# GpSimd sums each tile of exponentials in two instructions of 512 columns instead of one of 1024

## The chip, the cores and the metric

The kernel runs on all 8 cores of one Trainium2 chip. Each core works on 2 of 16 batch elements and never speaks to another. The metric is the device time of one execution, in microseconds, of the slowest core; lower is better. One core has TensorE (PE), VectorE (DVE), ScalarE (ACT), GpSimd (POOL) and the DMA queue of SyncE (SP), each with its own instruction stream, ordered among each other by semaphores.

## What is computed

A gated block: cross-attention of 256 tokens over 1601 context rows with a relative bias, then a mixture-of-experts FFN. Cut to what matters:

```python
x = x + tanh(g_xattn) * attention(layernorm(x), ctx)     # 16 query heads, 4 key heads, D = 64
    scores = (rope(Q) @ rope(K).T) * D**-0.5 + rel_pos_bias
    attn = softmax(scores)                               # exp, and the sum of exps over 1601 keys
    out = (attn @ V) @ Wo
x = x + tanh(g_ffn) * moe(layernorm(x))                  # 8 experts, top 2, hidden 512, gelu
```

The change touches only the sum in the denominator of the softmax.

## The kernel before

Attention runs in 8 units (`UNITS`: 2 batch elements x 4 key heads). A unit has 4 query heads x 256 tokens = 1024 columns (`UC`), and 13 tiles (`KT`) of 128 keys, the last of 65. Scores stand with keys on partitions and queries on columns. Step t of unit u does, each on its engine:

- TensorE: scores of tile t+1 (L758, L763) into one of two PSUM buffers `st`, exp(tile t-1) times V (L781), and, between these, matmuls for the row maxima of the next unit (L734), rotary projections for later units, the denominator of the unit before at t = 4 (`ones` times `esum`, L797) and its output projection (L808) at t = 11, in the last unit at t = 8.
- VectorE: the bias on the scores of tiles 0 to 4 (L1070; tile 0 in two halves), the maxima for the next unit (L1045, L1048), the residual (L1092). At t = 10 and 11 of units 5 and 6, and one each at t = 4 to 7 of unit 7, it computes the low halves of FFN weights (`chunk_low`, L1124: two SBUF inputs, 512 columns). The last four of these follow in the FFN. In the last unit it also copies the gate logits (L1140, `gate_start`, at t = 7) and sums five of the tiles itself (`DVE_SUMS` = 5, 7, 9, 11, 12: L1190, L1194).
- ScalarE: E = exp(scores) (L554) into a ring of 4 buffers (`ERING`). Exp of tile n waits until tile n-4 has been multiplied with V and summed. It also makes the high halves of FFN weights (L595), which the L1124s wait for.
- GpSimd: `add` sums E into `esum[:, u % 2]`: at t = 1 tiles 0 and 1 (L432), then one tile per step (L437). Each add waits for `e_up` (exp done) and for the add before, by `sum_up`. Between the adds stand the low halves of keys and queries (L444, L451), of the context in unit 1 (L456), and the normalisation `oraw * rden` at t = 6 (L462, 128x512).

All engines' orders are written out by hand as loops over (u, t). After unit 7 the FFN runs through 16 jobs, in which GpSimd (L493) and VectorE (L1214, L1217) split the hidden activations; no `add` is left there.

Of the kernel before, what the change touches and what calls it, by code (L numbers as in the profile page):

```python
# [27 lines left out]
KT = (S2 + 127) // 128  # L28
# [8 lines left out]
ERING = 4  # L37
# [63 lines left out]
def rows(t):  # L101

    return min(128, S2 - t * 128)


def pool_sums(u, t):

    return len([i for i in range(1, t + 1) if u < UNITS - 1 or i not in DVE_SUMS])
# [11 lines left out]
def flamingo_block(nc, x, ctxT, mask, g_x, g_f, wq, wk, wv, wo2, bias_f, bias_far, gateT, w1, b1T, w2, b2,  # L120
                   rope_k, rope_q, ident_in, out):
    F32, F16 = mybir.dt.float32, mybir.dt.float16
    ALU = mybir.AluOpType
# [5 lines left out]
    with ctx:  # L129
        def sb(name, shape, dt=F32):  # L130
            return ctx.enter_context(nc.sbuf_tensor(name, shape, dt))
# [4 lines left out]
        def sem(name):  # L136
            return ctx.enter_context(nc.semaphore(name))
# [9 lines left out]
        E = sb("E", [128, ERING, UC])  # L147
# [99 lines left out]
        s = {n: sem(n) for n in names}  # L247
# [150 lines left out]
        @block.gpsimd  # L398
        def _(pool):

            pool.memset(Q1[MROW:MROW + 2, :, :], BIG_Q).then_inc(s["init_pool"], 1)
            pool.memset(K1[MROW:MROW + 2, :, 0:S2], 1.0).then_inc(s["init_pool"], 1)
            pool.wait_ge(s["init_pool"], 2)

            def rope_sum(n_all):

                q, r = divmod(n_all, ROUNDS)
                pool.wait_ge(s["rope_mul"], n_all + 1)
                if q and r == 0:
                    pool.wait_ge(s["k_hi"], 2)  # L410
                    pool.wait_ge(s["k_lo"], 2)
                if r < KROUNDS:
                    n = min(KC, S2 - r * KC)
                    dst = kr[:, r * KC:r * KC + n]
                else:
                    n, dst = M, qr[:, (r - KROUNDS) * M:(r - KROUNDS + 1) * M]
                if n_all == KROUNDS:
                    pool.wait_ge(s["xt_ps"], 1)
                tmp = rtmp[:, n_all % RT, :, 0:n]
                pool.tensor_tensor(dst, tmp[:, 0, :], tmp[:, 1, :], ALU.add).then_inc(s["rope_add"], 1)  # L420

            def add(u, t):

                if t == 0 or (u == UNITS - 1 and t in DVE_SUMS):
                    return
                n, r = KT * u + t, rows(t)
                acc = esum[:, u % 2, :]
                pool.wait_ge(s["e_up"], n + 1)
                if t == 1:
                    if u >= 2:  # L430
                        pool.wait_ge(s["den_ps"], u - 1)
                    pool.tensor_tensor(acc, E[:, (n - 1) % ERING, :], E[:, n % ERING, :], ALU.add)\  # L432
                        .then_inc(s["sum_up"], 1)
                else:
                    last = t - 2 if u == UNITS - 1 and t - 1 in DVE_SUMS else t - 1
                    pool.wait_ge(s["sum_up"], (KT - 1) * u + pool_sums(u, last))
                    pool.tensor_tensor(acc[0:r], acc[0:r], E[0:r, n % ERING, :], ALU.add).then_inc(s["sum_up"], 1)  # L437

            def key_low(q, h):
                k0, n, _ = KHALVES[h]  # L440
                pool.wait_ge(s["k_hi"], 2 * q + h + 1)
                if h == 0 and q:
                    pool.wait_ge(s["k2_in"], 64 * q)
                pool.tensor_tensor(klp[:, k0:k0 + n], kr[:, k0:k0 + n], khp[:, k0:k0 + n], ALU.subtract)\  # L444
                    .then_inc(s["k_lo"], 1)

            def query_low(q):
                pool.wait_ge(s["q_hi"], q + 1)
                if q:
                    pool.wait_ge(s["q2_in"], 64 * q)  # L450
                pool.tensor_tensor(qlp[:, :], qr[:, :], qhp[:, :], ALU.subtract).then_inc(s["q_lo"], 1)  # L451

            def context_low(b, i):
                k0, n = CTX_PARTS[i]
                pool.wait_ge(s["ctx_hi"], 2 * b + i + 1)
                pool.tensor_tensor(ctx_hl[:, 1, k0:k0 + n], ctx_f[:, k0:k0 + n], ctx_hl[:, 0, k0:k0 + n], ALU.subtract)\  # L456
                    .then_inc(s["ctx_lo"], 1)

            def normalise(u):
                pool.wait_ge(s["rden_up"], 2 * u + 2)  # L460
                pool.wait_ge(s["o_sb"], u + 1)
                pool.tensor_tensor(onorm[:, :], oraw[:, :], rden[:, :], ALU.mult).then_inc(s["on_up"], 1)  # L462

            for r in range(ROUNDS):
                rope_sum(r)
            key_low(0, 0)
            key_low(0, 1)
            query_low(0)
            pool.wait_ge(s["wq_hi"], 2)
            pool.tensor_tensor(wq_hl[:, 1, 1], wq_f[:, 1], wq_hl[:, 0, 1], ALU.subtract).then_inc(s["wq1_lo"], 1)  # L470
            for r in range(AHEAD):
                rope_sum(ROUNDS + r)
            pool.wait_ge(s["wv_lo"], 1)
            pool.wait_ge(s["mask16_up"], 1)
            for u in range(UNITS):
                for t in range(KT):
                    add(u, t)
                    if (u, t) in LOWS:
                        q, h = LOWS[u, t]
                        key_low(q, h) if h < 2 else query_low(q)  # L480
                    if u == CTX_UNIT and t in (2, 3):
                        context_low(1, t - 2)
                    if u and t == NORM_STEP:
                        normalise(u - 1)
            normalise(UNITS - 1)
            for n in range(NJOBS):

                if n >= 2:
                    pool.wait_ge(s["down_ps"], n - 1)
                for a in range(2):  # L490
                    c = slice(a * JH, a * JH + LOW_CUT)
                    pool.wait_ge(s["hid_hi"], 2 * n + a + 1)
                    pool.tensor_tensor(hid_l[n % 2][:, c], hid[n % 2][:, c], hid_h[n % 2][:, c], ALU.subtract)\  # L493
                        .then_inc(s["hid_lo_pool"], 1)
# [3 lines left out]
        def _(act):  # L498
# [41 lines left out]
            def exp(u, t):  # L540
                n, r = KT * u + t, rows(t)
                if t < NEAR:
                    act.wait_ge(s["bias_done"], (NEAR + 1) * u + t + 2)
                else:
                    act.wait_ge(s["st_ps"], n + 1)
                if n >= ERING:

                    act.wait_ge(s["pv_ps"], n - ERING + 1)
                    ou, ot = divmod(n - ERING, KT)
                    if ou == UNITS - 1 and ot in DVE_SUMS:  # L550
                        act.wait_ge(s["sum_dve"], max(DVE_SUMS.index(ot), 1))
                    else:
                        act.wait_ge(s["sum_up"], (KT - 1) * ou + pool_sums(ou, max(ot, 1)))
                act.activation(E[0:r, n % ERING, :], stp[n % 2][0:r, :], ACT.Exp).then_inc(s["e_up"], 1)  # L554

            def attention_out(u):
# [73 lines left out]
            for v in range(VROUNDS):  # L630
                values_out(0, v, ("mp", "op")[v % 2])
            exp(0, 0)
            for u in range(UNITS):
                for t in range(KT):
# [41 lines left out]
        def _(pe):  # L676
            frees = {}

            def take(bk, *read_out):

                if bk in frees:
                    pe.wait_ge(*frees[bk])
                frees[bk] = read_out
# [101 lines left out]
            def denominator(u):  # L785

                take("mp", s["rden_up"], 2 * u + 1)
                parts = (u % 2,)
                if u < UNITS - 1:
                    pe.wait_ge(s["sum_up"], (KT - 1) * (u + 1))  # L790
                else:
                    pe.wait_ge(s["sum_up"], (KT - 1) * u + pool_sums(u, KT - 1))
                    pe.wait_ge(s["sum_dve"], len(DVE_SUMS) - 1)
                    parts = (u % 2, (u + 1) % 2)
                for i in parts:
                    for hf in range(2):
                        last = pe.matmul(mp[hf * D:hf * D + D, :], ones[:, 0:D], esum[:, i, hf * 512:hf * 512 + 512],  # L797
                                         start=(i == parts[0]), stop=(i == parts[-1]))
                last.then_inc(s["den_ps"], 1)
# [84 lines left out]
            for r in range(KROUNDS):  # L884
# [7 lines left out]
                if r == 3:  # L892
# [3 lines left out]
                    for j in range(TT):  # L896
                        last = pe.transpose(mp[:, j * 128:(j + 1) * 128], xn_first[:, j, :], ident[:, :])
# [21 lines left out]
            for u in range(UNITS):  # L919
                following = u + 1 < UNITS  # L920
                for t in range(KT):
# [12 lines left out]
                    if t == 4 and u:  # L934
                        denominator(u - 1)
# [22 lines left out]
            up(0)  # L958
            times_v(UNITS - 1, KT - 1)
            denominator(UNITS - 1)  # L960
            up(1)
            turn_weights(0)
# [455 lines left out]
```

## Time and profile before

| | us |
|---|---|
| median of 3 runs | 439.16 |
| the three runs | 476.22, 438.05, 439.16 |
| profiled execution, whole time | 437.9 |
| its span, slowest core (core 1) | 436.1 |
| spans of the other cores | 428.5 to 435.4 |

All cores run the same program; their rows differ by when they start, hardly by how long the stages take. In the profile's rows a line such as `290.22 5.12 POOL L437 ... x2` gives the start and the length of a run of two instructions of one line, in us; where spans of one engine overlap by some hundredths, that is how they are recorded. What ended an idle stretch stands in brackets.

### The profile page before, as it was taken

To read this page: it belongs to the slowest core of one execution; us is meant where nothing else is said; L and a number is where in the kernel's file an instruction comes from. 1 tells how busy PE (TensorE), PEld (TensorE's weight loads), DVE (VectorE), ACT (ScalarE), POOL (GpSimd) and SP (SyncE) were. 2 spreads that over 40 slices of the span, in tenths; PEclk is the share of its full clock that TensorE was granted. 3 is DMA by queue.
4 is the path that set the end of the run, shared out by engine and by line. 5 is a ranking of instruction groups with operands and counts; after the bars stand their busy time and mean duration, and the time that the engine had idled before them with its cause. 6 is when DMAs were issued, how large, how long until landed. Compare 5 with 4: busy or idle time off the path is not lost.

```text
span 436.1 us, 6314 instructions; the slowest of 8 cores (428.5 to 436.1 us)
## 1 busy us (share of the span) xinstructions
PE 383.0 (88%) x2144; PEld 168.9 (39%) x2144; DVE 326.6 (75%) x783; ACT 192.0 (44%) x265; POOL 302.5 (69%) x166
## 2 busy tenths in 40 slices
PE   0845879999999999999999999996998889888795
PEld 0533233332334233433433332231223223577684
DVE  4852979878686877468876858778778667599996
ACT  4324105345532634452344246353434575676451
POOL 8392018987998797587869887993897582255564
PEclk9995879999999999999999999997999898999999
DMA  6999500424400360213025132403000211000000
GB/s 158 291 191 234 152 0 2 123 97 113 144 2 1 79 180 20 56 37 108 0 61 165 35 83 105 129 0 96 2 0 13 85 49 49 2 0 2 2 15 12
DMA packets 13687, 31.53 MB, mean 72 GB/s; under 512 B 2084, under 2 KB 3374, under 8 KB 13656
## 3 DMA queue, kind: packets, MB, share of 16 engines
q1 hardware_dynamic: 13656, 31.14, 26.8%
q8 instruction: 17, 0.28, 0.3%
q14 instruction: 14, 0.11, 0.1%
HBM read 22.72 MB, written 0.33 MB: 53 GB/s over the span
## 4 chain that ended last, share of the span: by engine, by line
PE 63%; DVE 20%; issue 3%; ACT 3%; DVEq 0%; POOL 0%; ACTq 0%
PE op L781 21%; PE st L758 10%; PE pa L734 10%; PE st L763 9%; DVE arena L1214 5%; PE mp L687 3%; DVE arena L1124 2%; DVE pm L1048 2%; PE mp L797 2%; DVE junk L1045 2%; DVE X L1233 2%; PE mp L688 2%; PE mp L689 2%; PE mp L808 1%; DVE st L1070 1%
## 5 line engine op out<-in xcount | busy, mean ns | idle before, releaser
L437 POOL TENSOR_TENSOR esum<-esum,E 128x1024 f32<-128x1024 f32 (+1 forms) x83 | 196.2, 2364 | 31.6 <-ACT E L554 24.4
L554 ACT ACTIVATE E<-st 128x1024 f32<-128x1024 f32 (+1 forms) x104 | 106.4, 1023 | 174.4 <-PE st L763 93.0
L781 PE MATMUL op<-E,V 128*64 128x512 f32 (+1 forms) x416 | 113.4, 629 | 0.0
L758 PE MATMUL st<-Q,K 66*128 66x512 f16 (+1 forms) x208 | 78.4, 388 | 8.4 <-ACT E L554 8.4
L1048 DVE TENSOR_REDUCE pm<-pa 128x1 f32<-128x481 f32 x112 | 70.4, 652 | 18.5 <-PE pa L734 18.2
L763 PE MATMUL st<-Q,K 128*128 128x512 f16 (+1 forms) x208 | 79.0, 386 | 0.0
L734 PE MATMUL pa<-K,Q 65*128 65x320 f16 x224 | 76.2, 341 | 0.6 <-issue 0.3
L1045 DVE CUSTOM_DVE_ANT_0 junk<-pa,WB 128x320 f32<-128x320 f32 x112 | 54.2, 490 | 19.5 <-PE pa L734 14.3
L1070 DVE SCALAR_TENSOR_TENSOR st<-WB,anyb,st 128x512 f32<-128x512 f32 (+1 forms) x48 | 47.9, 1016 | 12.1 <-PE st L758 9.6
L734 PEld LDWEIGHTS pa<-K,Q 65*128 65x128 f16 x224 | 21.8, 98 | 68.1 <-DVE pm L1045 37.3
L493 POOL TENSOR_TENSOR arena<-arena 128x320 f16<-128x320 f32 x32 | 29.9, 936 | 23.7 <-DVE arena L1214 22.2
L758 PEld LDWEIGHTS st<-Q,K 66*128 66x128 f16 (+1 forms) x208 | 20.8, 100 | 48.2 <-ACT E L554 25.3
L432 POOL TENSOR_TENSOR esum<-E 128x1024 f32<-128x1024 f32 x8 | 18.9, 2357 | 26.0 <-ACT E L554 26.0
L781 PEld LDWEIGHTS op<-E,V 128*64 128x64 f32 (+1 forms) x416 | 21.5, 137 | 32.7 <-issue 25.6
L607 ACT ACTIVATE arena<-st,b_sb 128x256 f32<-128x256 f32 x64 | 24.8, 478 | 17.7 <-POOL arena L493 17.6
L420 POOL TENSOR_TENSOR arena<-arena 128x256 f32<-128x256 f32 (+1 forms) x14 | 11.4, 836 | 29.9 <-DVE arena L1013 29.9
L875 PE MATMUL pa<-arena 128*128 128x128 f16 x128 | 22.4, 220 | 9.2 <-DVE X L1233 7.4
L763 PEld LDWEIGHTS st<-Q,K 128*128 128x128 f16 (+1 forms) x208 | 20.3, 100 | 25.1 <-issue 6.3
L1124 DVE SCALAR_TENSOR_TENSOR arena<-stage,arena 128x512 f16<-128x512 f32 x16 | 24.4, 1552 | 4.7 <-ACT arena L595 4.7
L687 PE MATMUL mp<-arena 128*128 128x256 f16 (+2 forms) x56 | 15.2, 277 | 11.6 <-ACT V L536 8.7
L1214 DVE CAST arena<-arena 128x512 f16<-128x512 f32 x32 | 23.2, 726 | 1.5 <-ACT arena L607 1.4
L877 PE MATMUL pa<-arena 128*128 128x128 f16 x128 | 22.4, 219 | 0.0
(163 smaller groups left out, 562.2 us busy)
## 6 DMA issues: line engine op xcount, KB each, us to landing
WB<-bias_rel SPq DMA_DIRECT2D x8, 1536.0 KB, 8.8
K<-arena SPq DMA_DIRECT2D x24, 200.1 KB, 4.7
stage<-in_w SPq DMA_DIRECT2D x8, 512.0 KB, 4.3
Q<-arena SPq DMA_DIRECT2D x24, 128.0 KB, 2.4
arena<-in_ctxT SPq DMA_DIRECT2D x2, 512.0 KB, 9.5
arena<-in_rope_k SPq DMA_DIRECT2D x2, 512.0 KB, 9.0
stage<-in_wq SPq DMA_DIRECT2D x2, 512.0 KB, 12.1
arena<-in_ctxT SPq DMA_DIRECT2D x2, 288.5 KB, 11.6
```

The lines of the kernel that those rows point to most:

```text
L437: pool.tensor_tensor(acc[0:r], acc[0:r], E[0:r, n % ERING, :], ALU.add).then_inc(s["sum_up"], 1)
L493: pool.tensor_tensor(hid_l[n % 2][:, c], hid[n % 2][:, c], hid_h[n % 2][:, c], ALU.subtract)\
L554: act.activation(E[0:r, n % ERING, :], stp[n % 2][0:r, :], ACT.Exp).then_inc(s["e_up"], 1)
L734: pe.matmul(bank[bk][:, 0:n], Q1[0:MROW + 1, g, hq * 128:(hq + 1) * 128], K1[0:MROW + 1, g, k0:k0 + n], start=True, stop=True).then_inc(s[ ...
L758: last = pe.matmul(o, K1[0:XROW + 1, g, k], Q1[0:XROW + 1, g, cols], start=first, stop=not first)
L763: last = pe.matmul(o, K2[:, g, k], Q2[:, g, cols], start=first, stop=not first)
L781: last = pe.matmul(op[hf * D:hf * D + D, :], V[0:r, b, t, g * D:(g + 1) * D], E[0:r, n % ERING, hf * 512:hf * 512 + 512], start=(t == 0), ...
L1045: dve.tensor_tensor_reduce(junk[:, i % 2, 0:n], src, WB[v % 2][:, j, a:a + n], 1.0, -3.0e38, ALU.add, ALU.max, pm[:, hq, c:c + 1]).then_in ...
L1048: dve.tensor_reduce(pm[:, hq, c:c + 1], src, AX.X, ALU.max).then_inc(s["pa_max"], 1)
L1070: dve.scalar_tensor_tensor(p3, WB[u % 2][:, j0:j0 + nj, t * 128:t * 128 + w], anyb[:, b:b + 1], p3, ALU.mult, ALU.add).then_inc(s["bias_do ...
L1124: dve.scalar_tensor_tensor(W_l[:, c], stage[:, k % 2, c0:c0 + FC // 2], SW, W_h[:, c], ALU.mult, ALU.subtract)\
L1214: dve.tensor_copy(hid_h[n % 2][:, c], hid[n % 2][:, c]).then_inc(s["hid_hi"], 1)
```

## The change

Each add becomes two, of columns 0 to 511 and 512 to 1023, and each half adds 1 to `sum_up`. So all counts of `sum_up` that others wait for are doubled: in GpSimd's own waits, in ScalarE's wait before it overwrites a ring buffer, and in TensorE's wait before the denominator. Half `hf` of a tile waits for `2 * tiles - 1 + hf`: the same half of the tile before.

```diff
                 if t == 1:
                     if u >= 2:
                         pool.wait_ge(s["den_ps"], u - 1)
-                    pool.tensor_tensor(acc, E[:, (n - 1) % ERING, :], E[:, n % ERING, :], ALU.add)\
-                        .then_inc(s["sum_up"], 1)
+                    for hf in range(2):
+                        c = slice(hf * 512, hf * 512 + 512)
+                        pool.tensor_tensor(acc[:, c], E[:, (n - 1) % ERING, c], E[:, n % ERING, c], ALU.add)\
+                            .then_inc(s["sum_up"], 1)
                 else:
                     last = t - 2 if u == UNITS - 1 and t - 1 in DVE_SUMS else t - 1
-                    pool.wait_ge(s["sum_up"], (KT - 1) * u + pool_sums(u, last))
-                    pool.tensor_tensor(acc[0:r], acc[0:r], E[0:r, n % ERING, :], ALU.add).then_inc(s["sum_up"], 1)
+                    for hf in range(2):
+                        c = slice(hf * 512, hf * 512 + 512)
+                        pool.wait_ge(s["sum_up"], 2 * ((KT - 1) * u + pool_sums(u, last)) - 1 + hf)
+                        pool.tensor_tensor(acc[0:r, c], acc[0:r, c], E[0:r, n % ERING, c], ALU.add)\
+                            .then_inc(s["sum_up"], 1)
...
-                        act.wait_ge(s["sum_up"], (KT - 1) * ou + pool_sums(ou, max(ot, 1)))
+                        act.wait_ge(s["sum_up"], 2 * ((KT - 1) * ou + pool_sums(ou, max(ot, 1))))
...
-                    pe.wait_ge(s["sum_up"], (KT - 1) * (u + 1))
+                    pe.wait_ge(s["sum_up"], 2 * (KT - 1) * (u + 1))
                 else:
-                    pe.wait_ge(s["sum_up"], (KT - 1) * u + pool_sums(u, KT - 1))
+                    pe.wait_ge(s["sum_up"], 2 * ((KT - 1) * u + pool_sums(u, KT - 1)))
```

## Rows read from the trace of the kernel before

**Rows 1.** Spans and granted clock of all cores, the slowest core.

```profile
core 1: 436.1 us, clock 0.961
```

**Rows 2.** The page's part 1: busy time of each engine.

```profile
PE 383.0 (88%) x2144; PEld 168.9 (39%) x2144; DVE 326.6 (75%) x783; ACT 192.0 (44%) x265; POOL 302.5 (69%) x166
```

**Rows 3.** Busy time by stretch, one unit: length, busy of each engine (instructions), clock, DMA.

```profile
103.00:143.00 40.00, 39.28 (x192) 14.90 (x191) 30.88 (x79) 17.89 (x20) 34.85 (x17) 1.00 0.17 48
```

**Rows 4.** Who waited for whom: us in total, times, longest.

```profile
ACT E L554 <- PE st L763: 93.0, 51, 2.8
ACT E L554 <- DVE st L1070: 76.2, 35, 12.4
...
ACT E L554 <- DVE esum L1190: 4.3, 1, 4.3
```

**Rows 5.** Instructions in order of time, ScalarE and GpSimd, unit 7: start, length.

```profile
356.38 1.02 ACT L554 ACTIVATE E<-st 128x1024 f32<-128x1024 f32 x1 [0.90 <-PE st L763]
...
362.27 1.02 ACT L554 ACTIVATE E<-st 128x1024 f32<-128x1024 f32 x1 [4.34 <-DVE esum L1190]
...
349.80 2.35 POOL L437 TENSOR_TENSOR esum<-esum,E 128x1024 f32<-128x1024 f32 x1
```

**Rows 6.** Instructions in order of time, GpSimd, units 1 and 2.

```profile
122.83 1.27 POOL L462 TENSOR_TENSOR oraw<-oraw,rden 128x512 f32<-128x512 f32 x1
124.06 2.35 POOL L437 TENSOR_TENSOR esum<-esum,E 128x1024 f32<-128x1024 f32 x1
...
147.34 12.37 POOL L437 TENSOR_TENSOR esum<-esum,E 128x1024 f32<-128x1024 f32 x5
```

**Rows 7.** Instructions in order of time, GpSimd, end of unit 5 and unit 7.

```profile
290.22 5.12 POOL L437 TENSOR_TENSOR esum<-esum,E 128x1024 f32<-128x1024 f32 x2
...
353.18 2.36 POOL L437 TENSOR_TENSOR esum<-esum,E 128x1024 f32<-128x1024 f32 x1 [1.03 <-ACT E L554]
355.48 1.74 POOL L462 TENSOR_TENSOR oraw<-oraw,rden 128x512 f32<-128x512 f32 x1
357.48 2.49 POOL L437 TENSOR_TENSOR esum<-esum,E 128x1024 f32<-128x1024 f32 x1 [0.26 <-ACT E L554]
```

**Rows 8.** Instructions in order of time, VectorE, end of unit 5 and unit 7.

```profile
290.25 2.88 DVE L1124 SCALAR_TENSOR_TENSOR arena<-stage,arena 128x512 f16<-128x512 f32 x1
...
290.25 5.64 DVE L1124 SCALAR_TENSOR_TENSOR arena<-stage,arena 128x512 f16<-128x512 f32 x2
...
296.20 1.28 DVE L1124 SCALAR_TENSOR_TENSOR arena<-stage,arena 128x512 f16<-128x512 f32 x2
...
353.65 2.43 DVE L1124 SCALAR_TENSOR_TENSOR arena<-stage,arena 128x512 f16<-128x512 f32 x1 [0.62 <-ACT arena L595]
...
356.00 1.76 DVE L1124 SCALAR_TENSOR_TENSOR arena<-stage,arena 128x512 f16<-128x512 f32 x1
357.95 2.56 DVE L1124 SCALAR_TENSOR_TENSOR arena<-stage,arena 128x512 f16<-128x512 f32 x1 [0.18 <-ACT arena L595]
...
360.93 1.22 DVE L1190 TENSOR_TENSOR esum<-E 128x1024 f32<-128x1024 f32 x1
```

**Rows 9.** Instructions in order of time, TensorE: where it had stood idle, and tile 9.

```profile
299.92 0.61 PE L758 MATMUL st<-Q,K 66*128 66x512 f16 x1 [3.31 <-ACT E L554]
...
360.66 1.98 PE L808 MATMUL mp<-wo_sb,oraw 128*128 128x128 f32 x8 [2.33 <-DVE lg L1140]
...
365.35 1.08 PE L781 MATMUL op<-E,V 128*64 128x512 f32 x4
...
413.69 0.23 PE L875 MATMUL pa<-arena 128*128 128x128 f16 x1 [1.66 <-DVE X L1233]
```

**Rows 10.** Busy time by stretch, TensorE alone: length, busy (instructions), granted clock, DMA.

```profile
299.00:307.00 8.00, 7.08 (x18) 0.57 0.27 71
...
360.00:365.00 5.00, 4.34 (x15) 0.66 0.32 105
410.00:420.00 10.00, 7.52 (x96) 1.00 0.06 16
```

## Prediction, made before the changed kernel ran

> **What bounds the kernel now.** I read the spans of the cores first: the page is that of core 1, the slowest, 436.1 us [rows 1]. The profiled execution took 437.9 us, so 1.8 us lie around its span; the runs gave 438.05 and 439.16 us beside it (a third, 476.22, is an outlier that the median leaves out). The busy shares then show TensorE in front at 88% [rows 2]. The reader is to see there that GpSimd, which the change touches, is second in one sense only: 302.5 us busy, but in an attention unit of 40 us it works 34.85 us while TensorE works 39.28 [rows 3]. So the next question is whether anybody waits for GpSimd. In the list of waits ScalarE's exponential waits for TensorE's scores and for VectorE's bias, and once, in the last unit, for VectorE's own sum; a line with GpSimd's add as what it waits for is not there [rows 4]. The ring of four E buffers explains it: the exponential of tile n needs the sum of tile n-4. Tight places are in the last unit: exp of tile 8 starts at 356.38 and needs the add of tile 4, which ended at 352.15: 4.2 us to spare [rows 5].
>
> What remains is indirect: GpSimd and VectorE. The instruction lists of both engines at the end of unit 5 show it. L1124 (VectorE subtracts the high half of an FFN weight, both inputs in SBUF) takes 0.6 us when GpSimd is quiet (two in 1.28, spans overlapping), but two in 5.64 us while GpSimd is adding [rows 7, 8]. The two lists fit together to the hundredth: GpSimd's adds end at 292.6 and 295.34, the L1124s at 293.13 and 295.89, each 0.55 us after an add. In unit 7: add ends 355.53, L1124 ends 356.08; multiply L462 ends 357.22 and an L1124 at 357.77 (356.00 + 1.76); add ends 359.97, L1124 ends 360.51 [rows 7, 8]. So an L1124 waits for the whole GpSimd instruction that it meets, and runs then. It also costs GpSimd something: L462 in that place took 1.74 us instead of 1.27, and the pair of adds at 290.22 took 5.12 instead of 2.50 + 2.36 = 4.86 [rows 6, 7]. From both, the GpSimd instruction behind an L1124 works from 0.42 us after the end of the one before.
>
> These waits are on the path. VectorE owes the next unit's first bias (L1070) behind four L1124s, so TensorE sits idle 3.31 us before 299.92, and once more in this way ahead of unit 7; inside unit 7 it idles 2.33 us until VectorE has passed an L1124 and copied the gate logits (L1140) [rows 9]. After both kinds of idle the granted clock falls: 0.57 over 299 to 307, and 0.66 over 360 to 365, that is, part of these at the lower of its two levels, 1.2 GHz [rows 10]. The latter alone costs 5 x (1 - 0.66) = 1.7 us. An idle of 1.66 us in the FFN stage leaves the clock at 1.00 [rows 9, 10].
>
> **GpSimd's own cost.** The change turns each of the 8 x 12 - 5 = 91 adds of 1024 columns (8 units, tiles 1 to 12, less the five that VectorE sums in the last unit) into two of 512. I price by spacing from start to start. Dependent adds now follow each other every (12.37 - 2.36) / 4 = 2.50 us; an instruction that doesn't wait for the one before follows an add after 355.48 - 353.18 = 2.30 [rows 7]. A 512-column instruction of the same kind (L462, two f32 inputs in SBUF) is followed after 124.06 - 122.83 = 1.23 us [rows 6]. The new waits let a half depend only on the same half of the tile before, which is one instruction back and done. So a tile costs 2 x 1.23 = 2.46 us: 0.04 less where another add follows, 0.16 more where something else does. With some 8 of the first and 4 of the second per unit that is +0.3 us per unit; GpSimd's idle 5.15 us per unit of 40 hide it, so I take 0 (were GpSimd the bound, the 0.3 would count in each of 8 units, 2.4 us). Bounds: if each half pays the gap of a dependent add, 2.50 - 2.30 = 0.20, it costs 1.23 + 0.20 = 1.43 and a tile 2.86, +0.36; below, -0.04. By the upper end GpSimd falls back 12 x 0.36 = 4.3 us in a unit, still under its 5.15 us of air in the unit of 40 us [rows 3].
>
> The Trainium skill, page "Perfetto Trace Analysis", section "GPSIMD Engine Instruction", says to take a GpSimd instruction's reported span as unreliable and to time by the spacing of starts. By spans a tile would go from 2.36 to 2 x 1.27 = 2.54, that is 91 x 0.18 = 16 us more work instead of about none; neither is on the path.
>
> **The tile's second half** is summed later or earlier by at most that; the ones matmul of the denominator comes at step 4 of the next unit and waits for the count that is doubled with it: nothing. Exp, too, waits for both halves (doubled count): nothing. No DMA and no queue on SP is moved. The 91 extra instructions each need two more waits on GpSimd's sequencer, ahead of time while the half before runs: nothing.
>
> **VectorE's waits, units 5 and 6.** Here the obvious sum is wrong. It would say: two blocked L1124s, each waits for 1.2 us less, 2.5 us per unit. But GpSimd still has two tiles, now four halves, to add there, and the third and fourth L1124, which were free, now meet the remaining ones. Stepping through unit 5 with halves of 1.27, each effective 0.42 after an L1124 let it go: first half ends 291.27 (the run of adds began 0.2 us earlier, by 0.04 per tile), L1124 ends 0.55 later at 291.82; half 2 works 291.69 to 292.96, L1124 ends 293.5; half 3 works to 294.65, behind it L1092 and the third L1124 to 295.2; half 4 works 295.07 to 296.34, the fourth L1124 ends 296.9. Before, it ended at 297.48 [rows 8]. Gain 0.6 us; unit 6 ends with the same four L1124s and the same two tiles, and the same walk there gives 0.55. TensorE's idle becomes 2.7 us, still above the 2.33 that let the clock fall, so the fall stays. Bounds: 0 (VectorE isn't let in between halves and comes through after all four) to 2.5 each. I take 0.6 and 0.55, from the nearest rows.
>
> **Unit 7.** Here L1124s come singly. The one at 353.65 ends at 354.45 + 0.55 = 355.0 instead of 356.08, but the next waits for ScalarE's w_hi anyway. That one ends at 356.7, L462 at 357.8, the halves of the tile-8 add work 357.83 to 359.1 and from 359.52. The L1124 of 357.95 meets the first half: it ends at 359.65 instead of 360.51, gain 0.86 us, and TensorE's idle is 2.33 - 0.86 = 1.47 us. That is under the 1.66 us that kept the clock at 1.00 [rows 9, 10], so I take the fall as gone: another 1.7 us. What is late next: VectorE's sum L1190 now meets the second half (to 360.79) and ends at about 361.86 instead of 362.15, so exp of tile 9, which waited for it, comes only 0.29 us earlier: it ends at 362.27 + 1.02 - 0.29 = 363.0 [rows 5, 8]. TensorE would want that tile at 365.35 - 0.86 - 1.7 = 362.8 [rows 9]: gain 2.4 in place of 2.56. Bounds 0 to 2.56.
>
> The Trainium skill, page "SBUF — State Buffer", section "SBUF: two separate sides", says that GpSimd and a VectorE operation with two SBUF inputs take the shared port pair as an exclusive lock for a whole instruction, and the loser fully blocks. The ends 0.55 us after an add agree. By that rule alone, halving the GpSimd instruction halves the block: four long blocks in units 5 and 6 and one in unit 7 give 5 x 1.18 = 5.9 us, against 0.6 + 0.55 + 0.86 = 2.0 by stepping through the queue.
>
> **Sum**: 0.6 + 0.55 + 2.4 = 3.5 us less, of which 1.7 is the clock. 437.9 - 3.5 = 434.4 us by the profiled execution; that lies 0.7 us under the mean of the two undisturbed runs (438.6), so I forecast 435.2 us. About 2% (8.8 us) is what a measurement of this kernel can tell from no change.
>
> **Rivals.**
> - The clock still falls in unit 7, as a PE idle of 1.47 us after fp32 matmuls may not be like 1.66 us in the FFN: gain 2.0, 436.6 us. Chance 0.25.
> - Nothing comes through (VectorE gets in only after both halves, or halves cost 1.43 us): 0 to 0.5 us either way, 438 to 439 us. For it: halves queue without the gap of 2.50 - 2.36 = 0.14 us that dependent adds leave. Against it: L462 at 355.48 followed its add with no gap, and the L1124 came in between all the same [rows 7, 8]. Chance 0.2.
> - Much faster: the idle before units 6 and 7 shrinks below the point at which the clock falls; adds 8 x 0.43 = 3.4 us and, from the twin, some 1.7 us to the sum: 435.2 - 5.1 = 430.1 us; with free port handover (2.5 each instead of 0.6) 426. Against: 2.7 us is more than 2.33. Chance 0.1, half of it past 2%.
> - Slower: GpSimd becomes the bound. In a unit of 40 us it has 34.85 - 12 x 2.36 = 6.5 us of other work, so it is the bound once a half costs over (40 - 6.5) / 24 = 1.40 us, if all other units are like this one. At 1.5 us a unit takes 42.5: +2.5 in some six units, +15 us, 454 us. For it: 512-column adds with waits on a semaphore between them don't occur in the trace; against it, 1.23 of L462. Chance 0.05.
> - My forecast: 0.4.
>
> The range takes in the first four cases but for the far ends: 432 to 439.5 us. Faster by over 2%: 0.05; within 2%: 0.9; slower: 0.05.
>
> **What would show it.** In the changed kernel's trace: starts of halves 1.23 to 1.27 us apart (1.4 says that the gap is paid each time); the two L1124s at the end of units 5 and 6 at about 1.6 us each, and the two behind them at 1.4 to 1.8 instead of 0.6 (if these stay at 0.6, my queue model is wrong and the gain is larger); the last L1124 of unit 7 at 1.7 instead of 2.56; TensorE idle 2.7 us at the starts of units 6 and 7 and about 1.5 before L808 in unit 7, with a clock of 1.00 after it. Still no exp waiting for GpSimd. The prediction is wrong if exp waits for GpSimd's add anywhere, or if TensorE's idle before units 6 and 7 grows.

## The result, and the profile after

| | us |
|---|---|
| before, median of 20 runs | 438.44 |
| changed kernel, median of 20 runs | 436.46 |
| ratio, with its 95% interval | 0.9957 (0.9938 to 0.9976) |
| profiled execution of the changed kernel, whole / span of core 5 | 439.58 / 437.8 |

1.9 us less (438.4 x 0.0043): clear of noise, but far under 2%. The forecast was 435.2 us, 3.5 us less. Two of the 20 runs on each side (449.5 to 476.2 us) were in a slower state, with some cores at a lower granted clock; the ratio leaves them out. The profiled execution is one of the longer ones (its core 5 has the lowest granted clock of the eight, 0.941; why is told below), so stages and waits are compared here, not spans. The page and the lists of waits and groups of core 5, the slowest:

```profile
PE 385.8 (88%) x2144; PEld 168.0 (38%) x2144; DVE 324.6 (74%) x783; ACT 191.7 (44%) x265; POOL 315.1 (72%) x257
```

```profile
ACT E L559 <- PE st L768: 91.1, 50, 2.8
ACT E L559 <- DVE st L1075: 77.8, 34, 12.7
ACT E L559 <- POOL esum L434: 1.4, 1, 1.4
```

```profile
L441 POOL TENSOR_TENSOR esum<-esum,E 128x512 f32<-128x512 f32 x152 | 189.7, 1278 | 21.9 <-ACT E L559 21.6
```

GpSimd's recorded busy time rose by 12.6 us over [rows 2], 91 instructions more, and still no exponential waits for it. The list names GpSimd's sum once, for the exponential at 106.86 (unit 1, tile 2), because that signal came last in time; but the sum which this exponential needs, of tile 11 of unit 0, had ended at 101.75, and the idle of 1.35 us stands there before the change too, with VectorE's bias named. The few places of this kind on other cores are of the same sort (one is shown under e5_offset). By the spacing of starts the work stayed what it was:

```profile
148.16 12.32 POOL L441 TENSOR_TENSOR esum<-esum,E 128x512 f32<-128x512 f32 x10
160.44 1.26 POOL L467 TENSOR_TENSOR oraw<-oraw,rden 128x512 f32<-128x512 f32 x1
```

Ten halves take (160.44 - 148.16) / 10 = 1.23 us each, a tile 2.46, as forecast. Units 1 to 4 measure 40.1, 39.7, 42.1 and 37.6 us from first exponential to first exponential on core 1, before and after alike: in these units the change does nothing.

**Unit 7 went as forecast.** GpSimd, VectorE and TensorE of core 5 in order of time (start, length):

```profile
361.37 2.93 POOL L441 TENSOR_TENSOR esum<-esum,E 128x512 f32<-128x512 f32 x2
```

```profile
361.56 1.62 DVE L1129 SCALAR_TENSOR_TENSOR arena<-stage,arena 128x512 f16<-128x512 f32 x1 [1.28 <-ACT arena L600]
363.11 0.16 DVE L1145 COPY lg<-mp 128x16 f32<-128x16 f32 x1
```

```profile
363.32 1.16 PE L813 MATMUL mp<-wo_sb,oraw 128*128 128x128 f32 x8 [1.39 <-DVE lg L1145]
366.39 1.08 PE L786 MATMUL op<-E,V 128*64 128x512 f32 x4
```

```profile
362.00:367.00 5.00, 3.68 (x20) 1.00 0.39 105
```

The L1129 gets in between the two halves: 1.62 us instead of 2.56 [rows 8]. TensorE idles 1.39 us instead of 2.33 [rows 9] (1.39 to 1.49 on all eight cores), and the granted clock stays 1.00 where it was 0.66 [rows 10]. From the start of the output projection to the second batch of L786 behind it is 366.39 - 363.32 = 3.07 us; it was 365.35 - 360.66 = 4.69.

**The ends of units 5 and 6 did not.** Where VectorE has to wait for GpSimd, its instruction stands in the trace as a long one. Below it is "let in" if it gets its work done at the next boundary between two GpSimd instructions, and "held" if it waits past that. VectorE and GpSimd of core 5 at the end of unit 5:

```profile
291.12 5.81 DVE L1129 SCALAR_TENSOR_TENSOR arena<-stage,arena 128x512 f16<-128x512 f32 x2
297.25 1.28 DVE L1129 SCALAR_TENSOR_TENSOR arena<-stage,arena 128x512 f16<-128x512 f32 x2
```

```profile
291.12 5.21 DVE L1129 SCALAR_TENSOR_TENSOR arena<-stage,arena 128x512 f16<-128x512 f32 x1
```

```profile
289.57 6.20 POOL L441 TENSOR_TENSOR esum<-esum,E 128x512 f32<-128x512 f32 x5
```

One L1129 is held for 5.21 us, until 296.33, 0.56 us after the last half ends at 295.77. Four halves passed and it got in between none of them. Before, two L1124s waited for one add each; now one waits for both, and the pair takes 5.81 instead of 5.64. So it is in unit 5 on all 8 cores (5.78 to 5.83), and in unit 6 on cores 0, 2, 3, 6 and 7. On cores 1, 4 and 5 unit 6 looks as I had it for both, L1129s and halves in turn:

```profile
333.57 3.03 DVE L1129 SCALAR_TENSOR_TENSOR arena<-stage,arena 128x512 f16<-128x512 f32 x2
336.52 0.47 DVE L1097 SCALAR_TENSOR_TENSOR X<-mp,gates,X 128x256 f32<-128x256 f32 x1
336.92 3.03 DVE L1129 SCALAR_TENSOR_TENSOR arena<-stage,arena 128x512 f16<-128x512 f32 x2
```

TensorE's idle ahead of unit 6 is accordingly 3.46 to 3.51 us on all cores (3.29 to 3.32 before). Ahead of unit 7 it is 3.69 to 3.73 us where VectorE was held and 2.73 to 2.81 where it was let in (3.29 to 3.44 before). Core 5 at both places, core 0 at the second, and core 1 of the kernel before at the second:

```profile
300.96 0.53 PE L763 MATMUL st<-Q,K 66*128 66x512 f16 x1 [3.48 <-ACT E L559]
342.39 0.61 PE L763 MATMUL st<-Q,K 66*128 66x512 f16 x1 [2.73 <-ACT E L559]
337.12 0.61 PE L763 MATMUL st<-Q,K 66*128 66x512 f16 x1 [3.71 <-ACT E L559]
340.17 0.50 PE L758 MATMUL st<-Q,K 66*128 66x512 f16 x1 [3.44 <-ACT E L554]
```

**The clock behind these idles differs from core to core.** TensorE by stretch, 15 us around the starts of units 6 and 7 of core 1 (length, busy, granted clock, DMA):

```profile
292.00:307.00 15.00, 11.53 (x38) 0.77 0.23 70
332.00:347.00 15.00, 12.19 (x46) 0.89 0.24 72
```

and of core 5:

```profile
297.00:312.00 15.00, 11.52 (x32) 0.66 0.23 70
310.00:333.00 23.00, 23.00 (x95) 0.97 0.00 1
336.00:351.00 15.00, 12.27 (x40) 0.77 0.26 70
```

15 x (1 - 0.77) = 3.4 us lost, 15 x (1 - 0.89) = 1.7, or 15 x (1 - 0.66) = 5.1 on core 5 (the 0.97 from 310 on is the end of that same fall). Before, every core had one fall of 3.4 and one of 1.7 at these two places, and 1.7 in unit 7: 6.8 us in all. Now the fall inside unit 7 is gone on all eight, but the other two add up to 5.1 us on cores 1, 2, 3, 4 and 7, 6.8 on 0 and 6 (both falls are long), and 8.5 on 5 (5.1 and 3.4). From the first exponential of unit 5 to the end of the span the eight cores took 174.7 to 175.1 us before; now it is 172.7 to 173.7 on the five, 174.9 and 175.0 on the two and 175.9 on core 5. The gain is there on five cores, and the slowest core, which makes the time, is one of those that gave it back. VectorE being let in doesn't decide it: core 1 was let in and has 5.1, core 5 was let in and has 8.5.

### The profile page after: what moved, and what is told of

Read it like the earlier page. It is cut to its first block, busy times and chain, and to the rows that moved or that the text cites. A ratio compares the mean times of both kernels' runs of the same rounds, so it can differ in the third digit from the quotient of the medians.

```text
span 437.8 us, 6405 instructions; the slowest of 8 cores (429.9 to 437.8 us)
## 1 busy us (share of the span) xinstructions
PE 385.8 (88%) x2144; PEld 168.0 (38%) x2144; DVE 324.6 (74%) x783; ACT 191.7 (44%) x265; POOL 315.1 (72%) x257
## 4 chain that ended last, share of the span: by engine, by line
PE 63%; DVE 22%; issue 4%; DMA 4%; ACT 3%; POOL 1%; SPq 1%; DVEq 0%; ACTq 0%
PE op L786 20%; PE pa L739 10%; PE st L763 10%; PE st L768 9%; DVE arena L1219 5%; PE mp L692 3%; DVE arena L1129 2%; DMA Q<-arena 2%; DMA ident<-in_ident 2%; PE mp L802 2%; DVE X L1238 2%; PE mp L693 2%; PE mp L694 2%; ACT E L559 2%; DVE st L1075 2%
## 5 line engine op out<-in xcount | busy, mean ns | idle before, releaser
L441 POOL TENSOR_TENSOR esum<-esum,E 128x512 f32<-128x512 f32 (+1 forms) x166 | 207.8, 1282 | 21.9 <-ACT E L559 21.6
L559 ACT ACTIVATE E<-st 128x1024 f32<-128x1024 f32 (+1 forms) x104 | 106.4, 1023 | 175.1 <-PE st L768 91.1
L786 PE MATMUL op<-E,V 128*64 128x512 f32 (+1 forms) x416 | 114.0, 632 | 0.0
L763 PE MATMUL st<-Q,K 66*128 66x512 f16 (+1 forms) x208 | 79.3, 392 | 7.8 <-ACT E L559 7.8
L768 PE MATMUL st<-Q,K 128*128 128x512 f16 (+1 forms) x208 | 80.2, 392 | 0.0
L739 PEld LDWEIGHTS pa<-K,Q 65*128 65x128 f16 x224 | 21.9, 98 | 68.2 <-DVE pm L1050 37.3
L434 POOL TENSOR_TENSOR esum<-E 128x512 f32<-128x512 f32 x16 | 20.0, 1268 | 24.4 <-ACT E L559 24.4
L786 PEld LDWEIGHTS op<-E,V 128*64 128x64 f32 (+1 forms) x416 | 21.6, 137 | 33.2 <-issue 26.0
L1129 DVE SCALAR_TENSOR_TENSOR arena<-stage,arena 128x512 f16<-128x512 f32 x16 | 21.0, 1332 | 6.8 <-ACT arena L600 6.8
```

The lines of the kernel that those rows point to most:

```text
L441: pool.tensor_tensor(acc[0:r, c], acc[0:r, c], E[0:r, n % ERING, c], ALU.add)\
L739: pe.matmul(bank[bk][:, 0:n], Q1[0:MROW + 1, g, hq * 128:(hq + 1) * 128], K1[0:MROW + 1, g, k0:k0 + n], start=True, stop=True).then_inc(s[ ...
L763: last = pe.matmul(o, K1[0:XROW + 1, g, k], Q1[0:XROW + 1, g, cols], start=first, stop=not first)
L768: last = pe.matmul(o, K2[:, g, k], Q2[:, g, cols], start=first, stop=not first)
L786: last = pe.matmul(op[hf * D:hf * D + D, :], V[0:r, b, t, g * D:(g + 1) * D], E[0:r, n % ERING, hf * 512:hf * 512 + 512], start=(t == 0), ...
L1129: dve.scalar_tensor_tensor(W_l[:, c], stage[:, k % 2, c0:c0 + FC // 2], SW, W_h[:, c], ALU.mult, ALU.subtract)\
```

## The experiments

Three theories of when VectorE gets in between two GpSimd instructions. **1**: only where GpSimd pauses, waiting for its own last instruction. **2**: it depends on how far into a half VectorE asks. **3**: a long run of halves without a pause keeps VectorE out, and one pause lets it in for a while.

### e1_serial: every half waits for the one before

```diff
+                        if hf:
+                            pool.wait_ge(s["sum_up"], 2 * (KT - 1) * u + 1)
                         pool.tensor_tensor(acc[:, c], E[:, (n - 1) % ERING, c], E[:, n % ERING, c], ALU.add)\
...
-                        pool.wait_ge(s["sum_up"], 2 * ((KT - 1) * u + pool_sums(u, last)) - 1 + hf)
+                        pool.wait_ge(s["sum_up"], 2 * ((KT - 1) * u + pool_sums(u, last)) + hf)
```

> The changed kernel, but each half waits for the GpSimd half right before it, so that between any two halves GpSimd pauses until the first is done. In the changed kernel's trace the first L1129 (VectorE, two SBUF inputs) at the end of unit 5 is held for 5.2 us, over four halves without a pause, on all 8 cores, and in unit 6 on 5 of 8. Theory 1, the pause is what lets VectorE in: both units on all cores show L1129s of about 1.5 us each, no block over one half (1.9 us), and TensorE's idle before unit 6 falls from 3.47 to 2.7 to 3.0 us. Price: starts of halves 1.37 to 1.43 us apart instead of 1.23, GpSimd still not waited for; the time within 0.5% of the changed kernel (434 to 438 us). Theory 2, it is the moment inside a half at which VectorE asks that decides (0.29 to 0.35 us after its start: held; 0.38 to 0.52: let in), pause or not: some of the 16 pairs still show a block of more than 2.5 us.

Measured: ratio 0.9907 (0.9876 to 0.9939), median 434.11 us. No long block in any of the 16 pairs (units 5 and 6 of 8 cores). VectorE of core 1, units 5 and 6:

```profile
287.88 3.29 DVE L1131 SCALAR_TENSOR_TENSOR arena<-stage,arena 128x512 f16<-128x512 f32 x2
291.49 3.04 DVE L1131 SCALAR_TENSOR_TENSOR arena<-stage,arena 128x512 f16<-128x512 f32 x2
327.95 2.41 DVE L1131 SCALAR_TENSOR_TENSOR arena<-stage,arena 128x512 f16<-128x512 f32 x2
330.68 3.03 DVE L1131 SCALAR_TENSOR_TENSOR arena<-stage,arena 128x512 f16<-128x512 f32 x2
```

TensorE idles 2.72 to 2.76 us ahead of unit 6 and 2.1 to 2.4 ahead of unit 7. The price is there too: starts of halves 1.34 to 1.42 us apart. The falls of the clock add up to 3.4 us on seven cores (5.1 on core 0) instead of 6.8, which is most of the 4.1 us gained. Core 0 has its third fall inside unit 7, behind an idle of only 1.51 us:

```profile
354.38 1.39 PE L815 MATMUL mp<-wo_sb,oraw 128*128 128x128 f32 x8 [1.51 <-DVE lg L1147]
```

```profile
355.00:360.00 5.00, 5.00 (x17) 0.66 0.38 105
```

This is the walk through the queue of my prediction, with pauses. Theories 1 and 3 hold, theory 2 would have left some long blocks.

### e2_last_unit: halves in unit 7 alone

```diff
+HALVED = (7,)
...
+                parts = (slice(0, 512), slice(512, 1024)) if u in HALVED else (slice(0, 1024),)
```

with the counts of `sum_up` to match.

> Halves in unit 7 only, whole adds of 1024 in units 0 to 6. If the whole gain of the change is made in unit 7 (idle ahead of the output projection 1.4 instead of 2.33 us, and the clock that then stays up, 2.4 us) and units 0 to 6 lose 0.2 to 0.6 us by the halves: 435.5 to 436 us, 0.994 of before, equal to or up to 0.6 us better than the changed kernel. TensorE's idle at the start of units 6 and 7 as before, 3.3 and 3.4 us. If halving the adds of the earlier units helps too: this one is over 0.5 us slower than the changed kernel.

Measured: 0.9974 (0.9954 to 0.9995), 437.22 us beside 438.21. TensorE's idle was 3.29 to 3.33 us and 3.42 to 3.46 us ahead of units 6 and 7, as before, and 1.38 to 1.40 in unit 7 with L821 in 1.16 us, as in the changed kernel. So the gain of unit 7 is made by the halves of unit 7 and by nothing earlier. The falls at the starts of units 6 and 7 add up to 5.1 us on six cores and 6.8 on two: the longer falls come with whole adds too. Whether this kernel is better than the changed one (0.9957, other runs) can't be told: the intervals overlap; it was over 1 us slower than I had expected.

### e3_late: whole adds, the subtractions moved

```diff
+W_LOW = {(u + i, 12 - 12 * i): ((2 * (u - 5) + i, 0), (2 * (u - 5) + i, 1)) for u in (5, 6) for i in range(2)}
+W_LOW.update({k: v for k, v in W_STEPS.items() if k[0] == 7})
...
-                    for k, half in W_STEPS.get((u, t), ()):
+                    for k, half in W_LOW.get((u, t), ()):
                         chunk_low(k, half)
```

> The kernel before with whole adds; only the four L1124 subtractions at the end of units 5 and 6 are moved on VectorE: two behind the first bias of the next unit, two behind its second bias. If their waits for GpSimd's adds are what keeps TensorE idle there: the idle of 3.3 and 3.4 us falls under 1 us, the granted clock stays 1.00 over both unit starts (worth 3.1 and 1.7 us), together some 8 to 11 us: 427 to 430 us, ratio 0.975 to 0.982. Rival: moved, they meet the first adds of the next unit and hold up the bias of tiles 1 and 2 in turn: gain under 4 us, 434 us or more.

Measured: 0.9923 (0.9895 to 0.9951), 435.22 us; 8 to 11 us were expected and 3.4 came, as the rival had it. On core 1 units 5 and 6 fell from 37.8 and 40.2 to 34.7 and 36.4 us, 6.9 us together, with the clock at 1.00 at the start of unit 6, where 3.4 of the 6.9 us had been lost: the cost of these waits is shown. Unit 7 gave nearly half of it back (first to last exponential 33.4 us, it was 30.3; TensorE idles 5.8 us in it, it was 3.4, and the clock falls behind idles of 2.64 and 2.33 us, 1.7 us each): what follows the moved instructions on VectorE now meets GpSimd's first adds, even a tiny one:

```profile
335.40 1.66 DVE L1104 TENSOR_SCALAR std<-mv 128x2 f32<-128x2 f32 x1
339.68 2.40 DVE L1112 TENSOR_SCALAR arena<-X,mv,rstd 128x128 f32<-128x128 f32 x2 [0.23 <-ACT rstd L519]
```

### e4_delay and e5_offset: VectorE asks later

```diff
+                    if (u, t) in ((5, 10), (6, 10)):
+                        for i in range(2):
+                            dve.memset(pad[:, u - 5, i, :], 0.0)
                     for k, half in W_STEPS.get((u, t), ()):
```

and in e5_offset, in the same place:

```diff
+                        for i in range(u - 4):
+                            dve.tensor_reduce(pad[:, u - 5 + i:u - 4 + i], ident[:, :], AX.X, ALU.max)
```

> The changed kernel with two small VectorE memsets (128x40, some 0.1 us each) ahead of the first L1129 at the end of units 5 and 6, so that it asks some 0.2 us later in a half: at 0.5 instead of 0.3 us after its start. Theory 2 (the moment inside the half decides): the L1129s of unit 5 now end one half apart on all or nearly all cores (about 1.5 us each, two in 3.0 instead of 5.8), TensorE's idle 2.7 instead of 3.47 us. Theory 1 (no pause between halves, no entry): two in 5.6 us still on nearly all cores of unit 5. Time: within 1.5 us of the changed kernel either way, since the third and fourth L1129 then meet halves as well.

> The changed kernel with small VectorE reductions (128x128, some 0.2 us each) ahead of the first L1129: one in unit 5, two in unit 6, so that it asks at about 0.5 us after the start of a GpSimd half in unit 5 and 0.7 in unit 6, where in the changed kernel it was 0.28 to 0.35 (the memsets of the run before took 0.07 us each behind other work and moved it by nothing). Theory 2, the moment inside the half decides (let in from 0.4 us on): two L1129s in about 3.0 us in both units on all or nearly all cores. Theory 3, a long run of halves without any pause (21 or 26 us since GpSimd last waited) leaves no gap, wherever VectorE asks: two in 5.5 to 5.8 us still in unit 5 on all cores.

e4_delay (0.9971, 0.9938 to 1.0004) decided nothing by itself: two memsets took 0.14 us in all, mostly under the instruction ahead, and VectorE asked at the same 0.26 to 0.32 us into a half in unit 5. All pairs of unit 5 took 5.80 to 5.85 us. e5_offset (a single run, 436.88 us) moved the question to 0.38 to 0.43 us in unit 5, less than meant, and to 0.63 to 0.77 in unit 6. Unit 5 stayed held on 8 of 8 (5.71 to 5.73 us). In unit 6 core 1 asks 327.88 - 327.25 = 0.63 us into the half and is held:

```profile
327.88 5.47 DVE L1130 SCALAR_TENSOR_TENSOR arena<-stage,arena 128x512 f16<-128x512 f32 x2
```

In the changed kernel core 1 was let in at 329.43 - 329.00 = 0.43. So theory 2 falls. What does sort the cases is ScalarE. In the changed kernel, e4_delay and e5_offset, the half that VectorE meets started 0.08 to 0.13 us after the end of its tile's exponential in all nine pairs let in, and 0.18 to 0.30 us after it in all 39 that were held. I read this as a pause too short to see in the starts, which stay 1.23 us apart: the exponential came so late that GpSimd had to wait for it a moment. That is argued, not shown. Changed kernel, ScalarE of cores 1 (let in) and 0 (held), ends 328.87 and 326.77, the halves starting at 329.00 and 326.96:

```profile
327.85 1.02 ACT L559 ACTIVATE E<-st 128x1024 f32<-128x1024 f32 x1 [1.42 <-POOL esum L441]
```

```profile
325.75 1.02 ACT L559 ACTIVATE E<-st 128x1024 f32<-128x1024 f32 x1 [1.43 <-PE st L768]
```

(The releaser named for core 1 is the one whose signal came last in time. This exponential, of tile 11, needs the sum of tile 7, which had ended at 321.70, and the idle of 1.42 us is the same on both cores, so it cost nothing.)

### e6_pause: a single pause more

```diff
+                        late = 1 if u in (5, 6) and t == 11 and hf == 0 else 0
-                        pool.wait_ge(s["sum_up"], 2 * ((KT - 1) * u + pool_sums(u, last)) - 1 + hf)
+                        pool.wait_ge(s["sum_up"], 2 * ((KT - 1) * u + pool_sums(u, last)) - 1 + hf + late)
```

> The changed kernel with one pause more in units 5 and 6: the first half of tile 11 waits for the half right before it, all others as changed. The first L1129 asks during that half, behind the pause; the next boundaries have none. Theory 1 strict (VectorE gets in only at a boundary at which GpSimd pauses): held to the end of the four halves, two in 5.6 to 5.9 us. Theory 3 (a pause sets something right that then lasts over several boundaries): let in at the next boundaries, two in 2.4 to 3.1 us in both units on all cores, and TensorE idle 2.7 us instead of 3.47 before unit 6.

Measured (a single run): 433.54 us; all 16 pairs in 3.22 to 3.42 us, a little over the 3.1 that I gave. One wait, and VectorE gets in at boundaries that have no pause themselves. Theory 1 in its strict form falls, theory 3 stands. The pause moves GpSimd's halves later and so also the moment at which VectorE asks (0.08 to 0.28 us into a half), but that isn't what lets it in: in e9 below, core 2 asks in unit 6 at 330.41 - 330.07 = 0.34 us and is let in, where the changed kernel's held pairs of unit 6 asked at 0.33 to 0.37. Timed:

> The kernel with one pause ahead of tile 11 in units 5 and 6, timed: its profile showed TensorE's waits as my prediction had them. Predicted for the change before it ran: 3.5 us under before. If the long block at the ends of units 5 and 6 is what the change lacked: 433.5 to 435 us beside 438, ratio 0.989 to 0.992, and about 1 to 2 us under the changed kernel (0.9957).

Measured: 0.991 (0.9881 to 0.994), 434.11 us, within what I had expected. Core 1's units 5 and 6 take 37.3 and 38.5 us, beside 37.9 and 39.7 in the changed kernel.

### e9 and e10: how long one pause lasts

The same edit with `{5: 10, 6: 9}.get(u) == t`, then `{5: 8, 6: 7}.get(u) == t`.

> How long does one pause last? The changed kernel with one pause ahead of the first half of tile 10 in unit 5 (2.5 us, two boundaries, before the half in which the first L1130 asks) and of tile 9 in unit 6 (5 us, four boundaries). With the pause at tile 11, the half in which it asks, VectorE was let in on 16 of 16. Theory 3a, the eight GpSimd cores run apart little by little, so a pause is good for several halves: two L1130s in about 3.1 us in unit 5, and in unit 6 too or mostly. Theory 3b, only a half that was issued after a pause leaves the door open at its own end (GpSimd then has nothing issued ahead): two in 5.5 to 5.8 us in both, except in unit 6 where tile 11's exp ended 0.13 us or less before its half started.

> The same with the pause ahead of tile 8 in unit 5 (7.5 us, six boundaries) and tile 7 in unit 6 (10 us, eight boundaries). Theory 3a: between the case of 5 us and the 21 us at which VectorE is held: a mixture, or held in unit 6. Theory 3b: held in both, two in 5.5 to 5.8 us, but for unit 6 on cores where tile 11's exp came last.

e9 (a single run, 435.23 us): let in on 16 of 16, pairs of 3.17 to 3.42 us. e10 (a single run, 436.23 us), VectorE of core 1:

```profile
289.19 3.40 DVE L1130 SCALAR_TENSOR_TENSOR arena<-stage,arena 128x512 f16<-128x512 f32 x2
292.91 3.04 DVE L1130 SCALAR_TENSOR_TENSOR arena<-stage,arena 128x512 f16<-128x512 f32 x2
328.64 5.77 DVE L1130 SCALAR_TENSOR_TENSOR arena<-stage,arena 128x512 f16<-128x512 f32 x2
```

Unit 5 is let in on 8 of 8, six halves behind the pause (one spacing of 1.40 us, then 1.22 to 1.24). Unit 6 is held on 8 of 8, but says nothing of 10 us: the normalisation stands between tiles 6 and 7 there, the wait was long met, and no start shows a pause (1.22 to 1.23 us throughout). These eight held pairs met a half that started 0.17 to 0.24 us after its exponential's end, as the 39 above. So a pause lasts for 7.5 us at least. In the changed kernel 26 us after one were too many on 8 of 8 cores (unit 5), and 21 us on 5 of 8 (unit 6). Theory 3b falls; where between 7.5 and 21 us it ends is open.

### e7 and e8: towards a better kernel

Both take the moved subtractions of e3_late, with halves that pause (e7) and with the changed kernel's halves (e8).

> Both edits that helped: halves that each wait for the one before, and the four L1131 subtractions of units 5 and 6 moved behind the next unit's first and second bias. Moving alone took 3.1 and 3.8 us from units 5 and 6 (37.8 and 40.2 to 34.7 and 36.4 us between first exponentials) and gave 3 us back in unit 7, where tiny VectorE operations were held by whole adds for up to 1.6 us and the output projection still came 2.33 us late with the lower clock behind it. With halves the last two should shrink: unit 7 at 27 to 30 us instead of 33.4. Sum: 8 to 10 us less than before, 428 to 430 us, ratio 0.978 to 0.983. If the two gains overlap instead: no better than 0.99.

> The same move of the four subtractions in the changed kernel itself, whose halves don't pause. If the long block at the ends of units 5 and 6 is the only harm of halves without a pause, this one is as fast as the one with pauses, within 0.3%: 428 to 431 us. If halves without a pause hold VectorE in unit 7 too, it is 1 to 3 us slower.

e7: 0.9904 (0.9865 to 0.9942), 432.94 us: worse than I expected. GpSimd at 1.34 to 1.42 us a half finishes a unit so late that the first two moved subtractions meet it again (both of them on five cores, one on the others), and on those five TensorE and its clock pay. Core 1:

```profile
293.96 3.44 DVE L1134 SCALAR_TENSOR_TENSOR arena<-stage,arena 128x512 f16<-128x512 f32 x2
```

```profile
297.87 0.38 PE L744 MATMUL pa<-K,Q 65*128 65x481 f16 x1 [2.32 <-DVE pm L1055]
```

```profile
299.00:303.00 4.00, 4.00 (x14) 0.62 0.46 165
```

e8: **0.9814 (0.9778 to 0.9849), 429.24 us** beside 437.67, faster than both kernels (whether by 2% over the kernel before, the interval leaves open). GpSimd is done, the pair takes 1.28 us, and the clock stays up; VectorE and TensorE's stretch of core 1:

```profile
292.49 1.28 DVE L1132 SCALAR_TENSOR_TENSOR arena<-stage,arena 128x512 f16<-128x512 f32 x2
```

```profile
290.00:310.00 20.00, 18.20 (x77) 1.00 0.17 53
```

Units 5 and 6 take 34.7 and 36.4 us as in e3_late, and unit 7 29.2 us instead of 33.4: tiny operations are now held by halves (the one of 1.66 us above takes 0.58), TensorE's two idles there are 1.56 and 1.49 us instead of 2.64 and 2.33, and the two falls behind them, 3.4 us, are gone. I had thought e7 and e8 equal; they differ by the cost of the pauses. On all eight cores of e8 the clock is at 1.00 throughout units 5 to 7. From the first exponential of unit 5 to the end of the span every core takes 167.6 or 167.7 us, some 7.3 less than before. In units 5 to 7 TensorE of core 1 idles 7.0 us instead of 9.5, and 6.8 us of falls are gone. So the clock is the larger part; the two don't simply add up to the gain.

## Why the prediction was right, and where it was not

- **GpSimd's own cost**: right. 1.23 us a half by the spacing of starts, no exponential late, units 1 to 4 unchanged. A tile costs the 2.46 us of the forecast, and spans alone would have shown 12.6 us of extra work that isn't there.
- **Units 5 and 6, 0.6 and 0.55 us**: this step failed. The sentence that failed is "So an L1124 waits for the whole GpSimd instruction that it meets, and runs then": from it I took for granted that VectorE gets in between any two halves. The rival had named the sign to look at, that halves queue without the gap of 0.14 us which dependent adds leave. I set against it one L1124 let in ahead of L462 at 355.48, but GpSimd had paused 2.3 us before that, for an exponential [rows 7]. Behind 26 us without a pause VectorE was let in on no core: TensorE's idle went from 3.31 to 3.47 us, and its growing was the prediction's own sign of being wrong. The step's bound at 0, that VectorE "comes through after all four", was what happened in unit 5, and in unit 6 on 5 of 8 cores; on the other 3 the step through the queue held, with L1129s of 1.42, 1.77, 1.36 and 1.75 us on core 1. With one pause (e11) the measured gain is 0.5 us in unit 5, 37.8 to 37.3, beside the predicted 0.6.
- **Unit 7, 0.86 us of idle**: right, 2.33 - 1.39 = 0.94. **The clock, 1.7 us**: right, 4.69 - 3.07 = 1.62. But the reason given, an idle shorter than 1.66 us, is no rule: in e1 core 0's clock fell behind 1.51 us at this place, and in e3 core 5's stayed at 1.00 behind 2.33 us.

```profile
355.84 1.16 PE L811 MATMUL mp<-wo_sb,oraw 128*128 128x128 f32 x8 [2.33 <-DVE lg L1143]
```

```profile
353.00:363.00 10.00, 7.67 (x37) 1.00 0.28 91
```

- **The cap at 2.4 us**: wrong place, and too high. I took the L781 at 365.35 for tile 9; it is tile 8, so exp of tile 9 limits nothing there, and 0.94 + 1.62 = 2.56 us came through. What is late next stands further on: TensorE's denominator waits for VectorE's last sum, which moved by less. That sum stands behind the gate's small operations. Two of them, of 16 columns, now meet GpSimd's halves of tile 10 and take 0.93 and 1.19 us; before they ran ahead of that add, in 0.17 us each.

```profile
368.60 0.93 DVE L1158 TENSOR_TENSOR wsel<-pr,r 128x16 f32<-128x16 f32 x1
369.57 1.19 DVE L1159 TENSOR_TENSOR wsel<-wsel,iota_r 128x16 f32<-128x16 f32 x1
375.16 1.94 PE L802 MATMUL mp<-esum,ones 128*64 128x512 f32 x8 [0.42 <-DVE esum L1199]
```

  From the second batch behind the projection to the end of the span it is now 437.8 - 366.39 = 71.4 us, it was 436.1 - 365.35 = 70.75: 0.66 is given back, 1.9 us remain.
- **"The fall stays", ahead of units 6 and 7**: it stays, but I counted it as a constant. It is 1.7 or 3.4 us, once 5.1, and on three of eight cores both are now long. The terms add up within 0.3 us: core 1 gains 0.94 + 1.62 of unit 7 and 0.63 by being let in (3.44 - 2.81), loses 0.16 ahead of unit 6 and 0.66 at the end, 2.4 us, and measures 175.05 - 172.72 = 2.3; core 0 has 0.94 + 1.62 - 0.15 - 0.27 (3.71 - 3.44) - 0.66 = 1.5, less 1.7 for the longer fall, -0.2, and measures 174.98 - 174.93 = 0.05. The time goes by the slowest core.
- **The total**: 3.5 predicted, 1.9 measured. Missing are the 1.15 of units 5 and 6 and, between the 2.4 taken for unit 7 and the 2.56 - 0.66 = 1.9 that came, 0.5. That makes 1.65, just the difference, but in part by luck: cores with two long falls lose another 1.7, and in unit 6 some cores were let in. How often each run draws these can't be read from one profile, so the split of the 1.9 us stays open. The time, 436.46, lies within 432 to 439.5, and nearest to the rival at 436.6, for another reason than that rival's.

The Trainium skill, page "SBUF — State Buffer", section "SBUF: two separate sides", has the port pair locked for one whole instruction. The lengths in unit 7 and in e1 agree (0.55 us after an instruction's end); the block of 5.21 us over four instructions goes beyond one. The Trainium skill, page "GPSIMD Engine Reference", section "Instruction dispatch", says that consecutive instructions are no barrier among GpSimd's cores, and each goes on to the next as soon as its own share is done. That would fit theory 3: without a pause they run apart until the port is never free of all of them at once. No run here shows single cores, so this is argued, not shown.

## What to carry to other kernels

Cutting an instruction of GpSimd shortens the blocks of VectorE only if VectorE gets in between the pieces; where the pieces queue without a wait for 20 us or more, it may not (held in 13 of 16 pairs here), and one wait on an own semaphore, at 0.2 us, restores it (e6, e9). Count what remains in GpSimd's queue when VectorE arrives: shorter pieces only redistribute the waiting unless GpSimd runs dry; moving VectorE's two-input instructions to where GpSimd is idle (and their followers too) brought 3.4 us by itself here, and some 8 with the cut, against 1.9 for the cut alone. Where TensorE waits behind such an instruction, look at each core's clock behind the wait: here the clock was worth more than the waits (in e8 6.8 us of falls are gone and 2.5 us of idle), and where only some of the falls go, the slowest core may keep the longest.

## What the runs showed of the hardware that I had not expected

- A VectorE instruction with two SBUF inputs was held over four GpSimd instructions in a row (5.21 us), with GpSimd's starts 1.23 us apart throughout. In the changed kernel, e4_delay and e5_offset, nine pairs that met a half whose exponential had ended 0.13 us or less before were let in, 39 with 0.18 us or more were held.
- A single pause of 0.17 to 0.2 us (one spacing of 1.40 to 1.42 us instead of 1.23) let VectorE in for at least six halves, 7.5 us.
- A TensorE idle of 1.39 to 1.49 us left the clock at 1.00 in unit 7 on all cores; 2.33 us at the same place had brought it down on all of them. The length alone doesn't decide: 1.51 us there brought it down on one core of e1 (0.66 over 355 to 360), and 2.33 us left it at 1.00 on one core of e3.
- The fall of the clock behind an idle of 2.7 to 3.5 us cost 1.7 us on some cores and 3.4 on others (5.1 on one), in the same place of the same program. What decides it was not settled.
- A VectorE operation of 2 columns (L1104) was held 1.66 us by a whole add, and took 0.58 us with halves.
